# A four-layer gated model on one core: fewer zero products in the dense attention, and another order in front of the second mixture

### What does this kernel compute?

```python
# layer 2, feed-forward: every expert chooses tokens
router_logits = silu(h @ router_w1) @ router_w2          # 16 experts
expert_probs = softmax(router_logits.transpose(0, 2, 1), axis=-1)
expert_weights, token_indices = top_k(expert_probs, 32)
expert_weights /= expert_weights.sum(-1) + 1e-9
gate = silu(expert_inputs @ w1); value = expert_inputs @ w2
expert_out = (gate * value) @ w3                         # weighted, scatter-added

# layer 3, attention: one head over all 128 features, no projections
att_weights = key @ value.T / sqrt(128)
att_probs = softmax(att_weights, axis=-1)
att_outputs = att_probs @ value
x = x + tanh(g) * layer_out                              # h, key = layernorm(x)
```

### Which lines change?

On TensorE the second early up goes behind the router's 16 products, and the zero products in front of the two groups' transposes in the dense attention go from 9 and 6 to 1 and 2. On ScalarE the two router activations go behind the copy of the last tile (the first stood ahead of it, the second behind the first silu), ahead of the first silu and of the second split of x. On VectorE the second split and the first two products move from ahead of the router's steps to between them. Nothing else is changed, and the same values are computed.

```diff
--- before.py
+++ after.py
@@ -944,10 +944,10 @@
                     last = mm(o[:, :], hi, xT_lo[:, ts], start=False)
                 last.then_inc(up_psum, 1)
 
-            def early_ups(f, state):
-
-                for j, (k, c) in enumerate(pair_order(f, 0)[:EARLY_UPS[f]]):
-                    up(f, state, 0, j, k, c)
+            def early_ups(f, state, which):
+
+                for j in which:
+                    up(f, state, 0, j, *pair_order(f, 0)[j])
 
             def tile_sums(f, t, p2=None):
 
@@ -1226,13 +1226,13 @@
             pe.wait_ge(e1_added, 8 * (NT - 1))
             mha(2, 3, while_draining=last_drain)
             router_hidden(1)
-            early_ups(1, states[1])
-
+            early_ups(1, states[1], range(1))
             for half in range(2):
                 pe.wait_ge(r1_ready, half + 1)
                 for t in range(4 * half, 4 * half + 4):
                     last = mm(bank[6][:, 256 + t * 16:256 + (t + 1) * 16], r1[:, t * P:(t + 1) * P], rw2[:, :])
             last.then_inc(r2_psum, 1)
+            early_ups(1, states[1], range(1, 2))
 
             pe.wait_ge(r2_ready, 1)
             nc.tensor.transpose(bank[7][:, 0:P], r2[:, :, :], ident).then_inc(r2T_psum, 1)
@@ -1264,7 +1264,7 @@
                         if i == 3:
                             last.then_inc(s3_psum, 1)
             for g in range(2):
-                keep_warm(9 - 3 * g, 3 - g)
+                keep_warm(1 + g, 3 - g)
                 pe.wait_ge(p3_ready, g + 1)
                 for k in range(2):
                     last = nc.tensor.transpose(bank[2 + g][:, k * P:(k + 1) * P], p3[:, 4 * g + 2 * k:4 * g + 2 * k + 2, :], ident)
@@ -1432,8 +1432,6 @@
                         split_up(f, 0, k + 3)
                     if k == 0:
                         split_x(f, 0)
-                    if k == 3 and f == 1:
-                        router_hidden(0)
                 return hook
 
             def router_hidden(half):
@@ -1546,9 +1544,10 @@
                 self_values(g)
             combT_halves(1, (6, 3))
             mha(2, 3, while_draining=early_splits(1))
+            router_hidden(0)
+            router_hidden(1)
+            silu(1, states[1], 0, 0)
             split_x(1, 1)
-            silu(1, states[1], 0, 0)
-            router_hidden(1)
             silu(1, states[1], 0, 1)
             router_2()
 
@@ -2271,6 +2270,7 @@
                 dve.wait_ge(r2_psum, 1)
                 v.tensor_copy(r2[:, :, :], bank[6][:, 256:256 + NT * 16].rearrange("p (t e) -> p e t", t=NT))\
                     .then_inc(r2_ready, 1)
+                product(1, states[1], 0, 0)
                 dve.wait_ge(r2T_psum, 1)
                 src = bank[7][:, 0:P].rearrange("p (f s) -> p f s", f=2)
 
@@ -2278,6 +2278,8 @@
                     return ap.unsqueeze(2).broadcast_to([P, 2, S])
                 link(v.reduce_max(rcol[:, :], src, AX))
                 v.tensor_tensor(rwork[:, :, :], src, over_tokens(rcol[:, :]), ALU.subtract).then_inc(dve_to_act, 1)
+                split_x(1, 1)
+                product(1, states[1], 0, 1)
                 dve.wait_ge(act_to_dve, 4)
                 link(v.reduce_sum(rcol[:, :], rp[:, :, :], AX))
                 link(v.reciprocal(rcol[:, :], rcol[:, :]))
@@ -2301,9 +2303,6 @@
                 link(v.reciprocal(rcol[:, :], rcol[:, :]))
                 link(v.tensor_scalar(rcol[:, :], rcol[:, :], gates[:, 6:7], None, ALU.mult))
                 v.tensor_tensor(rsel[:, :, :], rp[:, :, :], over_tokens(rcol[:, :]), ALU.mult).then_inc(rsel_ready, 1)
-            split_x(1, 1)
-            for j in range(2):
-                product(1, states[1], 0, j)
             choice_router(lambda j: product(1, states[1], 0, 2 + j))
             ffn(1, states[1], 5)
```

### Where does the old version spend its time?

One profiled execution on the slowest core, in us unless ns is written; L12 is line 12 of the kernel. 1 busy time (PEld: TensorE's weight loads), 2 busy tenths in 40 slices (PEclk: granted clock), 3 DMA queues, 4 the chain that ended last, 5 costly groups with the idle time before them and its releaser, 6 DMA issues.

```text
span 484.1 us, 14470 instructions
## 1 busy us (share of the span) xinstructions
PE 452.3 (93%) x5945; PEld 339.5 (70%) x5960; DVE 325.9 (67%) x754; ACT 229.3 (47%) x531; POOL 164.4 (34%) x263
## 2 busy tenths in 40 slices
PE   8899889999998899999868999999999898999996
PEld 3567656884676456777636787878777556889885
DVE  5887556764675799888836855545543568688785
ACT  1425653313357341667775424444443447556651
POOL 4446521253373321888640212112220320121191
PEclk9999999999999999999999999999999999999999
DMA  8990006331000000000000211222112202124211
GB/s 280 339 189 6 25 1 202 122 126 44 3 5 3 1 1 1 4 5 3 24 24 0 70 42 51 61 66 62 52 47 68 66 2 80 34 76 152 98 57 55
DMA packets 29474, 30.82 MB, mean 64 GB/s; under 512 B 2256, under 2 KB 25312, under 8 KB 29408
## 3 DMA queue, kind: packets, MB, share of 16 engines
q1 hardware_dynamic: 28240, 28.22, 19.6%
q10 hardware_dynamic: 1168, 1.66, 1.2%
HBM read 29.29 MB, written 0.59 MB: 62 GB/s over the span
## 4 chain that ended last, share of the span: by engine, by line
PE 78%; DVE 6%; issue 6%; ACT 4%; POOL 4%; DMA 0%; ACTq 0%; POOLq 0%; DVEq 0%
PE psum L624 75%; POOL rstd_slot L1747 1%; PE psum L768 1%; PE psum L1101 1%; DVE x_norm L1903 1%; POOL shift_slot L1749 1%; POOL x_tok L1732 1%; DVE hid L2023 1%; POOL w_up_lo L1759 1%; ACT act_out L1467 1%; PE psum L638 1%; PE psum L848 0%; ACT act_out L1447 0%; POOL var_slot L1744 0%; DVE x_tok L2104 0%
## 5 line engine op out<-in xcount | busy, mean ns | idle before, releaser
L1759 POOL TENSOR_TENSOR w_up_lo<-w_up,w_up_hi 128x512 fp32r<-128x512 f32 (+1 forms) x32 | 38.6, 1207 | 202.0 <-ACT w_up_hi L1421 130.2
L624 PEld LDWEIGHTS psum<-w_dn,hid 128*32 128x32 f32 (+1 forms) x1344 | 79.4, 137 | 11.3 <-issue 6.1
L624 PE MATMUL psum<-w_dn,hid 128*32 128x128 f32 (+1 forms) x1344 | 84.6, 275 | 2.0 <-DVE hid L2045 0.7
L624 PE MATMUL psum<-xT_hi,w_up_lo 128*128 128x512 f32 x136 | 59.4, 437 | 4.4 <-DVE hid L2023 2.9
L1915 DVE TENSOR_REDUCE raw_max<-psum 128x8 f32<-128x512 f32 x64 | 41.2, 686 | 21.2 <-PE psum L624 21.1
L624 PE MATMUL psum<-xT_lo,w_up_hi 128*128 128x512 f32 x136 | 53.5, 393 | 0.0
L624 PE MATMUL psum<-xT_hi,w_up_hi 128*128 128x512 f32 x136 | 53.4, 392 | 0.0
L1398 ACT ACTIVATE probsT<-psum 128x1024 f32<-128x1024 f32 x32 | 32.8, 1024 | 42.3 <-PE psum L624 42.3
L2175 DVE TENSOR_TENSOR hid<-act_out,psum 128x512 f32<-128x512 f32 x28 | 19.2, 687 | 37.2 <-ACT act_out L1569 37.1
L1689 POOL TENSOR_TENSOR k_blk<-kT,const 128x512 f32<-128x512 f32 x24 | 25.3, 1057 | 47.6 <-PE psum L624 39.6
L624 PE MATMUL psum<-zero_bf 128*128 128x512 bf16 x137 | 37.1, 406 | 2.0 <-POOL zero_bf L1655 0.9
(11 more groups left out here) (238 smaller groups left out, 941.4 us busy)
## 6 DMA issues: line engine op xcount, KB each, us to landing
comb_row<-combine SPq DMA_DIRECT2D x17, 512.0 KB, 4.0
v_blk<-in_value_zeros SPq DMA_DIRECT2D x2, 2048.0 KB, 18.1
w_up<-in_L_ffn_w SPq DMA_DIRECT2D x32, 128.0 KB, 2.3
w_dn<-in_L_ffn_w SPq DMA_DIRECT2D x16, 128.0 KB, 2.1
w_up<-in_L_ffn_mlp_w SPq DMA_DIRECT2D x8, 256.0 KB, 2.6
hid<-in_ctx SPq DMA_DIRECT2D x2, 512.0 KB, 16.0
w_up<-in_L_ffn_gate_up_proj SPq DMA_DIRECT2D x8, 128.0 KB, 2.4
w_dn<-in_L_ffn_mlp_w SPq DMA_DIRECT2D x8, 128.0 KB, 2.1
```

The source lines that it names most:

```text
L624: return nc.tensor.matmul(o, l, r, start=start, stop=stop)
L1759: pool.tensor_tensor(w_up_lo[:, slot, 0:m], w_up[:, slot, 0:m], w_up_hi[:, slot, 0:m].bitcast(F32), ALU.subtract).then_inc(w_lo_ready[f], 1)
```

### How long did it take before?

| | |
|---|---|
| time, median of 3 runs | 487.26 us |
| the profiled execution's own time | 485.9 us |
| its span in the trace | 484.1 us |
| PE (TensorE products) busy | 452.3 us, 93% |
| DVE (VectorE) busy | 325.9 us, 67% |
| ACT (ScalarE) busy | 229.3 us, 47% |
| POOL (GpSimd) busy | 164.4 us, 34% |
| products of zeros (zero_bf 128x512) | x137, 37.1 us |
| granted TensorE clock, mean | 1.0 of full speed |

### Faster or slower?

About level: a run takes 0.45% less time than it did.

The changed kernel takes 486.24 us (median of 20 runs, 483.56 to 487.67) where the kernel before takes 487.95 us in as many runs beside it (485.94 to 492.55). The ratio is 0.9955, with a 95% interval of 0.9934 to 0.9976: 0.45% less, about 2.2 us. In a later set of runs the same pair gave 485.63 us (12 runs) and 487.71 us (23 runs), ratio 0.9965 (0.9943 to 0.9988). The two ratios differ by 0.1%, within their intervals.

A forecast was written before the change was run, and what follows sets the result against it. The prediction took TensorE (93% busy) to bound the kernel, with gains from the serial ScalarE and VectorE chains it waits for or idles beside: 487.26 - 0.4 - 0.65 = 486.2 us, range 485.1 to 487.4.

The forecast's parts named there:

- within 0.3%: Whole kernel: time within 0.3% of before, chance 0.57, against 0.33 for faster by over 0.3% and 0.10 for slower.
- The last tile's copy ahead: In front of the second mixture: copy put before table load and activation ends near 252.6, 1.3 us earlier.
- Part of it is given back by the second up: Before the second mixture: second up and its silu delay exponentials to 260.65; of 2.5 us won, 0.4 remain.
- The mis-sized term: Before the second mixture: VectorE's moved split and product, 0.69 us each behind the subtraction, end at 260.85.
- The zero products: Dense attention: transposes come about 1.7 us earlier, reciprocal gains only 0.7 us of VectorE's idle time, 0.65 us reaches the end.
- The fear for the clock: Around 388 us: TensorE gaps over 1 us drop its clock to 1.2 GHz, giving 489.5 us; slower had chance 0.10.

### Why was the prediction right in direction and range, and half short in the size of the gain?

The prediction said 486.2 us, 1.05 us (0.22%) less, as the sum of 0.4 us from the router's chain in front of the second mixture and 0.65 us from the dense attention. The time measured was 486.24 us, but beside runs of the kernel before at 487.95 us; the gain was 1.7 us between the medians and 2.2 us (1.2 to 3.2) by the ratio. A gain of 0.45% was more than the "within 0.3%" that was held likeliest. That the time itself came out at 486.24 us is luck: the prediction started from 487.26 us, 0.7 us under the kernel before as measured beside it, and put the gain about as much too small.

**The main cause of the outcome is two waits shortened on the path, 1.56 us together in the traces.** In front of the second mixture, the stretch from the last tile's normalising to the up that waits for the third product took 12.94 us before and 12.27 us after, also with the new order alone. In the dense attention, the stretch from the last scatter products to the first up of the third mixture took 20.33 us before and 19.44 us after, and 19.46 us with the zero products cut alone.

**The last tile's copy ahead: right.** The prediction had the copy 1.3 us earlier, as it stood behind a 1.28 us table load and a 0.60 us activation. On the scale of the trace before (0.47 us less than the trace after) it ends at 252.59 in place of 253.91, 1.32 us earlier. TensorE's wait for it fell from 1.67 to 0.35 us. With only ScalarE's order changed, the same stretch took 11.61 us, 1.33 us less.

**Part of it is given back by the second up: right, with its size off.** The prediction had it that the exponentials wait for the second up, its silu and the exp table, and that 0.4 us stays. The mechanism held: in the whole change the silu of the second up starts at 258.84, the table load at 259.45 and exp at 260.75, right behind it. The Trainium skill, "ScalarE: Activation LUTs", section "Table sets: the hidden batching unit", tells to do all work of one table set before switching, and gives about 2.7 us for a load. The trace shows less, 1.28 us, with exp 0.02 us behind it (259.45 + 1.28, then 260.75). With only ScalarE's order changed this load was hidden, since exp waited another 1.16 us for VectorE behind it. What stays is 0.67 us, not 0.4. The exponentials were sized well: on the scale of the trace before they ended at 260.59, and 260.65 was worked out. The mis-sized term is VectorE's: the two moved steps behind its subtraction were put to end at 260.85, behind exp, and ended at 260.29. The subtraction itself ended at 259.09, 0.38 us ahead of what 260.85 less twice 0.69 leaves; the two moved steps took 1.20 us and not 1.38, as each starts before the one ahead of it has ended. VectorE waited 0.33 us for exp; ScalarE bound here, not VectorE.

**The zero products: right mechanism, size off.** Of the 1.7 us that the first group's transposes come earlier, only VectorE's idle time ahead of the reciprocal can be won. That idle time was 0.71 us, the prediction let 0.65 us reach the end, and 0.89 us did. The reciprocal starts before the step ahead of it has ended (388.14 against 387.80 + 0.42), which the idle time does not count: from the start of the stretch it came 9.72 us in before and 8.91 us now, 0.81 us earlier. The normed tiles are ready 0.82 us earlier too (15.78 and 14.96 us in). The rest lies behind them: before the change the transposes of these tiles started 0.23 us after the tiles were there (395.42 against 395.19), behind zero products, and now they start 0.05 us after (394.24 against 394.19). So they come 1.00 us earlier, of which 0.89 us reaches the first up. With eight zero products more the dense attention grew by 1.75 us, so a product costs its 0.22 us where it stands on the path and less where another chain takes over.

**The fear for the clock: it did not come true for the whole change, and the clock has a share that was not foreseen.** The strongest way to the other side was a fall of the granted clock in the new gaps near 388 us, to 489.5 us. None of the three traces with fewer zero products shows one between 380 and 400 us (1.0 in each), and the whole change took 487.67 us at most. With the zero products cut alone no run of 12 kept a mean clock of 1.0, so that a part of this fear may hold there; its trace has a fall at 416 us, but so has a trace that keeps them. But TensorE's clock is not always at its upper level in any of these kernels: over the runs the mean granted clock lies between 0.982 and 1.0, and by a straight line fitted to 148 runs of all the kernels 0.001 of it costs 0.36 us. The whole change had 0.9973 on the mean of 32 runs, the kernel before 0.9955 in 56. That is 0.0018, worth 0.65 us, and with the 1.2 us that the same fit leaves at equal clock makes the 1.9 us by which the means differ. The fit can't say whether the change raised the clock or met it higher by chance. The Trainium skill, "TensorE: Matmul & The Clock Gate", section "Part 1: The HAM clock gate (the "warmup" mystery)", says that the activity monitor's windows run freely, so that one kernel meets the clock differently from run to run; the runs agree that it differs, as unchanged code gave 0.982 in one execution and 1.0 in another, and do not show why.

**What stays open.** Why the whole change had fewer deep falls (none at 0.99 or under in 32 runs, against 7 in 56) is not settled. Neither half has it alone: with the new order and the old zero products the mean clock was 0.9947, with the zero products cut alone 0.9933. Filling TensorE's 1.67 us wait in the kernel before did not bring it either (0.9955, 4 of 12 runs at 0.99 or under). With 12 runs each, chance can't be ruled out. Open too is why the chains' 1.56 us show as 1.2 us at equal clock; the interval of that value is about 0.3 us wide to each side. And the best mix was not run: ScalarE's new order with the old order on TensorE and VectorE, which shortened its stretch by 1.33 us, together with the fewer zero products, 0.87 us.

### What carries over to other kernels?

Filler products cost nothing only as long as the engine they stand beside is the slower one; compare their end with the moment at which the next input is ready, and let the first chain that takes over tell what cutting them brings. When an activation with a table load stands in front of a small copy that another engine waits for, put the copy first, and then look at what else the new order makes the next table load wait for: here the second up and three steps of VectorE, moved in between the router's steps, gave back half of what the copy had won (0.66 of 1.33 us). For changes of 1 us in 500, measure the distance between two fixed instructions in the trace, since the whole time carries waits for transfers and falls of the clock that are as large.

### What did the runs show of the hardware that was not expected?

- The granted clock fell to half though TensorE has no wait over 1.67 us in any of the eight traces. With 17 and 6 zero products it fell inside a wait of 1.67 us and read 0.67 and 0.50 in the stages from 254 to 262 us. The same wait in two other traces brought no fall, and a wait of 1.55 us that ends between 240 and 245 us in all eight traces was followed by a fall in three of them. With the new order and the old zero products it was 0.63 from 416 to 420 us, with TensorE busy throughout the stage:

```profile
412.00:416.00 4.00, 3.79 (x20) 2.52 (x19) 3.33 (x5) 2.83 (x6) 1.61 (x1) 1.00 0.08 28
416.00:420.00 4.00, 4.00 (x20) 3.69 (x20) 2.54 (x6) 0.75 (x2) 0.00 (x0) 0.63 0.21 63
```

- A fall of 0.004 in the mean clock costs 1.6 to 1.9 us: that much lies between the 19 runs of the kernel before at a mean clock of 1.0 and its 18 at 0.996 (485.61 and 487.51 us as medians, 485.84 and 487.45 us as means). It is more than either half of the change brought.
